# A transformer block on one Trainium2 core: loads, splits and engine orders of the opening rearranged

**Profiler page.** How to read it: one execution, slowest core, us unless ns; L and a number is a source line. 1 busy time by engine, 2 the same in 40 slices (tenths; PEclk the granted TensorE clock), 3 DMA queues, 4 the chain that set the end, 5 groups by cost and what they waited for, 6 DMA issues and landing times.

```text
span 219.4 us, 4833 instructions
## 1 busy us (share of the span) xinstructions
PE 173.9 (79%) x1764; PEld 139.0 (63%) x1764; DVE 148.9 (68%) x262; ACT 105.2 (48%) x170; POOL 147.5 (67%) x313
## 2 busy tenths in 40 slices
PE   5394837285787698999899989998996997889853
PEld 5293736274766477868786868696865775646532
DVE  1799959979589549976986698579669657023121
ACT  1714532134546356547664757465554645647210
POOL 7597779961399777992898299739968466164400
PEclk9859999978899799999999999999999999999965
DMA  5439999149999905581759095717560010010101
GB/s 162 139 76 249 183 175 197 34 109 140 152 193 170 157 12 102 74 142 33 127 86 136 8 140 90 114 45 99 110 93 0 4 51 0 9 48 3 48 0 48
DMA packets 24445, 20.60 MB, mean 94 GB/s; under 512 B 2589, under 2 KB 24166, under 8 KB 24422
## 3 DMA queue, kind: packets, MB, share of 16 engines
q1 hardware_dynamic: 23024, 19.18, 51.7%
q10 hardware_dynamic: 1398, 1.12, 1.7%
HBM read 3.22 MB, written 2.10 MB: 24 GB/s over the span
## 4 chain that ended last, share of the span: by engine, by line
PE 29%; POOL 28%; DVE 15%; ACT 8%; issue 7%; DMA 6%; SPq 3%; ACTq 2%; POOLq 0%; DVEq 0%
POOL probs L418 10%; DVE row_max L735 7%; PE bankA L991 6%; PE pso L965 3%; PE bankA L1060 3%; DMA q_stack<-max_rows 3%; POOL y L436 3%; POOL xs L430 3%; DMA k_stack<-k_parts 3%; SPq L304 3%; PE pso L971 3%; POOL k_parts L247 3%; POOL xs L426 3%; POOL q_parts L247 2%; ACT probs L522 2%
## 5 line engine op out<-in xcount | busy, mean ns | idle before, releaser
L418 POOL TENSOR_SCALAR_AFFINE_SELECT probs<-probs 128x256 f32<-128x256 f32 x128 | 51.5, 433 | 30.5 <-ACT probs L522 30.5
L735 DVE TENSOR_REDUCE row_max<-ps 128x4 f32<-128x1024 f32 (+1 forms) x48 | 58.2, 1216 | 13.6 <-PE ps L919 7.4
L522 ACT ACTIVATE probs<-ps 128x1024 f32<-128x1024 f32 x48 | 49.0, 1021 | 24.1 <-PE ps L940 18.2
L923 PE MATMUL ps<-k_stack,q_stack 96*128 96x128 bf16 x128 | 18.7, 223 | 3.8 <-DVE row_max L735 3.5
L940 PE MATMUL ps<-q_stack,k_stack 99*128 99x256 bf16 x128 | 19.9, 278 | 2.1 <-DMA q_stack<-max_rows 2.1
L783 DVE TENSOR_TENSOR o_sum<-bankB,o_masked 128x272 f32<-128x272 f32 x16 | 7.0, 438 | 18.0 <-PE bankB L1038 18.0
L925 PE MATMUL ps<-k_stack,q_stack 125*128 125x128 bf16 x128 | 18.6, 222 | 0.0
L796 DVE TENSOR_TENSOR y<-bankA,y 128x512 f32<-128x512 f32 x8 | 5.5, 691 | 19.0 <-PE bankA L1060 19.0
L965 PE MATMUL pso<-probs,v_sb 128*32 128x256 f32 x256 | 17.8, 397 | 0.0
L1060 PE MATMUL bankA<-wo_sb,oT 128*128 128x256 f32 x64 | 17.7, 425 | 0.0
L242 POOL TENSOR_SCALAR q_parts<-q_rest 128x256 bf16<-128x256 f32 x16 | 6.2, 402 | 14.8 <-DVE q_rest L765 14.8
(11 more groups left out here) (147 smaller groups left out, 422.8 us busy)
## 6 DMA issues: line engine op xcount, KB each, us to landing
q_stack<-q_parts SPq DMA_DIRECT2D x48, 128.0 KB
k_stack<-k_parts SPq DMA_DIRECT2D x48, 128.0 KB
x_all<-in_L_attn_x_dram SPq DMA_DIRECT2D x8, 256.0 KB, 4.7
out_dram<-y SPq DMA_DIRECT2D x8, 256.0 KB, 2.6
k_stack<-fixed_k SPq DMA_DIRECT2D x4, 256.0 KB, 6.9
q_stack<-fixed_q SPq DMA_DIRECT2D x4, 256.0 KB, 8.4
y<-in_L_attn_Wqkv_dram ACTq DMA_DIRECT2D x3, 256.0 KB, 4.0
wo_sb<-in_L_attn_Wo_dram ACTq DMA_DIRECT2D x1, 256.0 KB, 4.5
```

The lines of the kernel that those rows point to most:

```text
L418: ins = pool.affine_select(out=v[:, h:h + 2], in_=v[:, h:h + 2], compare_op=ALU.is_ge, fill=0.0, base=0, pattern=[[0, 2], [1, P]], channel ...
L522: act.activation(probs[:, i, :], ps2[:], ACT.Exp, scale=SCALE).then_inc(exp_done, 1)
L735: dve.tensor_reduce(dst, src, AX_X, ALU.max).then_inc(max_done, 1)
L923: pe.matmul(ps[:, h * S:h * S + P], q_stack[0:PROD, s, hh, P:S], k_stack[0:PROD, s, hh, 0:P], start=True, stop=True)
```

**Timings so far.**

| | before |
|---|---|
| time, median of 2 | 223.2 us |
| profiled execution: its own time, and its span | 221.09 us, 219.4 us |
| PE busy | 173.9 us (79%) |
| DVE busy | 148.9 us (68%) |
| POOL busy | 147.5 us (67%) |
| ACT busy | 105.2 us (48%) |
| mean granted TensorE clock | 0.941 |
| DMA, moved in all | 20.60 MB, 94 GB/s on average |

**Task.**

```python
xn = layernorm(x)                                  # x: (8, 256, 256) f32
kqv = (xn @ Wqkv + bqkv).reshape(b, s, 3, 16, 16)
q, k, v = kqv[:, :, 0], kqv[:, :, 1], kqv[:, :, 2]
scores = einsum('bsnh,btnh->bnst', k, q) / sqrt(16)
scores = triu(scores) + -10000.0 * tril(ones, k=-1)
attn = softmax(scores, axis=2)
att = einsum('bnkq,bknh->bqnh', attn, v).reshape(b, s, 256) @ Wo + bo
xq = clip(xn / in_scale, -448, 448).astype(float8_e4m3fn) * in_scale
out = x + att + xq @ (w8 * w8_scale).T
```

**Change tried.** All of x is loaded ahead: batches 1 to 4 before anything else but batch 0 and the biases, 5 to 7 behind the blocks of batch 0. The fixed rows are finished on GpSimd before the weights are split, go into stack 0 by the same DMAs as before, and are copied from stack 0 into the other stacks. The split of the query-and-key weights goes in two halves, the query's first; the projection of batch 0 begins with the product of the two high halves. The DMA of the maxima is issued by ScalarE in place of SyncE. The fill of `v_sb` with ones moves from GpSimd to VectorE. The moments of batches 5 to 7 and the Newton steps of their inverse roots are spread over n = 0 and n = 1. More idle transposes run on TensorE in the opening. Some other operations of the prologue change places. The loop is otherwise the same.

```diff
 def load_fixed(s):                                    # SyncE
-    for dst, rows in ((k_stack, fixed_k), (q_stack, fixed_q)):
-        sp.dma_start(dst[PROD:P, s], rows[:].unsqueeze(1).to_broadcast([FIXED, H, S])).then_inc(fixed_landed[s], 16)
+    if s == 0:
+        for dst, rows in ((k_stack, fixed_k), (q_stack, fixed_q)):
+            sp.dma_start(dst[PROD:P, s], rows[:].unsqueeze(1).to_broadcast([FIXED, H, S])).then_inc(fixed_landed[s], 16)
+        return
+    sp.wait_ge(fixed_landed[0], fixed_done(0))
+    sp.wait_ge(no_rows_ready, 1)
+    sp.dma_start(k_stack[PROD:P, s], k_stack[PROD:P, 0]).then_inc(fixed_landed[s], 16)
+    sp.dma_start(q_stack[ROW_MASK:K_MAX, s], q_stack[ROW_MASK:K_MAX, 0]).then_inc(fixed_landed[s], 16)
+    sp.dma_start(q_stack[ROW_MAX:ROW_MASK, s], no_rows[:]).then_inc(fixed_landed[s], 16)
...
-            load_x(1)
+            for b in range(1, 5):
+                load_x(b)
             sp.wait_ge(fixed_ready, 1)
             load_fixed(0)
-            load_x(2)
-            load_x(3)
-            load_x(4)
             first_parts(0)
             other_parts(0)
+            for b in range(5, B):
+                load_x(b)
             load_fixed(1)
             first_parts(1)
             other_parts(1)
-            max_to_stack(0)
-            load_x(5)
+            load_fixed(2)
             first_parts(2)
-            load_fixed(2)
             other_parts(2)
-            load_x(6)
-            load_x(7)
             load_fixed(3)
             for n in range(LAST + 1):
...
-                if n + 1 < B:
-                    max_to_stack(n + 1)
...
+            for j in range(2):                            # GpSimd, behind the fixed rows
+                pool.wait_ge(wqk_ready, j + 1)
+                cols = slice(j * D, j * D + D)
+                for k in range(KT):
+                    ins = pool.tensor_tensor(wqk_lo[:, k, cols]..., wqkv_sb[:, k, cols]..., wqk_hi[:, k, cols]..., ALU.subtract)
+                ins.then_inc(wqk_lo_ready, 1)
             pool.wait_ge(wv_ready, 1)
             pool.tensor_tensor(wv_lo[:], ...).then_inc(wv_lo_ready, 1)
-            pool.memset(v_sb[:], 1.0).then_inc(v_ones_ready, 1)
+            split(pool, 0, "q", 2)
+            pool.memset(no_rows[:], 0.0).then_inc(no_rows_ready, 1)
...
                 causal(n, 0)                              # GpSimd, in the loop
                 causal(n, 1)
+                if n == 1:
+                    guess_std(pool, 3)
+                    newton(pool, 3)
                 if p < B:
                     split(pool, p, "q", 2)
+                if n == 1:
+                    newton(pool, 3)
+                    newton(pool, 3)
...
                 causal(n, 5)
-                if n == 0:
-                    inverse_std(pool, 3)
...
                 act.activation(max_rows[:], ...).then_inc(max_rows_ready, 1)
+                act.wait_ge(max_rows_ready, b + 1)        # ScalarE, in max_out
+                act.dma_start(q_stack[ROW_MAX:ROW_MASK, b % STACKS], max_rows[:]).then_inc(max_landed, 16)
...
+            dve.memset(v_sb[:], 1.0).then_inc(v_ones_ready, 1)   # VectorE, first of all
-            moments(0)
+            moments(0, stats_of(0))
...
             def project_qk(b, qk):                        # TensorE
-                pe.wait_ge(xT_lo_ready, b + 1)
+                products = ((wqk_lo, xT_hi), (wqk_hi, xT_lo), (wqk_hi, xT_hi))
+                if b == 0:
+                    products = products[::-1]
+                    pe.wait_ge(wqk_ready, j + 1)
+                    pe.wait_ge(xT_ready, 1)
+                else:
+                    pe.wait_ge(xT_lo_ready, b + 1)
...
-            for _ in range(18):
+            for _ in range(24):
                 pe.transpose(ps1[:, 0:P], ident[:], ident[:])
...
-            pe.wait_ge(wqk_lo_ready, 1)
+            keep_warm(6)
             project_qk(0, "q")
             project_qk(0, "k")
             pe.wait_ge(wv_lo_ready, 1)
             project_v(0)
+            keep_warm(8)
             transpose_x(1)
+            keep_warm(6)
             project_qk(1, "q")
```

More of the change, by code:

```diff
@@ L76, in stack_done, with fixed_done @@
     return 16 * (2 * BLOCKS * (use_of(b) + 1) + use_of(b))
+def fixed_done(s):
+    return 16 * (2 if s == 0 else 3)
 def slot(half, h):
@@ L189, in build @@
         fixed_landed = [sem(f"fixed{s}_landed") for s in range(STACKS)]
-        v_ones_ready = sem("v_ones_ready")
+        v_ones_ready, no_rows_ready = sem("v_ones_ready"), sem("no_rows_ready")
         b_ready, b_mm, b_col_ready = sem("b_ready"), sem("b_mm"), sem("b_col_ready")
@@ L248, in split @@
             ins.then_inc(s2, 1)
-        def inverse_std(eng, g):
[L253 to L268, removed]
-            eng.wait_ge(moments_ready, g + 1)
[L270 to L276, removed]
@@ new lines, in then, with of_group @@
+        def then(eng, g, ins):
+            rstd_steps[g] += 1
+            ins.then_inc(rstd_step[g], 1)
+            eng.wait_ge(rstd_step[g], rstd_steps[g])
+        rstd_steps = [0] * len(XG)
+        def of_group(g):
+            lo, hi = TB * XG[g][0], TB * XG[g][1]
+            return var_eps[:, lo:hi], rstd_a[:, lo:hi], rstd[:, lo:hi], std[:, lo:hi]
+        def inverse_std(eng, g):
+            v, a, r, s = of_group(g)
+            eng.wait_ge(root_ready, g + 1)
+            then(eng, g, eng.reciprocal(r, s))
+            then(eng, g, eng.scalar_tensor_tensor(out=a, in0=v, scalar=-0.5, in1=r, op0=ALU.mult, op1=ALU.mult))
+            then(eng, g, eng.tensor_tensor(a, a, r, ALU.mult))
+            then(eng, g, eng.scalar_tensor_tensor(out=r, in0=a, scalar=1.5, in1=r, op0=ALU.add, op1=ALU.mult))
@@ new lines, in guess_std, with newton @@
+        def guess_std(eng, g):
+            v, a, r, s = of_group(g)
+            eng.wait_ge(moments_ready, g + 1)
+            then(eng, g, eng.tensor_scalar(v, mean_var[:, TB * XG[g][0]:TB * XG[g][1], 1], EPS, None, ALU.add))
+            then(eng, g, eng.tensor_scalar(r.bitcast(I32), v.bitcast(I32), -0.5, float(0x5F3759DF), ALU.mult, ALU.add))
+        def newton(eng, g):
+            v, a, r, s = of_group(g)
+            then(eng, g, eng.tensor_tensor(a, r, r, ALU.mult))
+            then(eng, g, eng.tensor_tensor(a, a, v, ALU.mult))
+            then(eng, g, eng.tensor_scalar(a, a, -0.5, 1.5, ALU.mult, ALU.add))
+            then(eng, g, eng.tensor_tensor(r, r, a, ALU.mult))
@@ L320, in other_parts @@
                         to_stack(b, qk, which)
-            def max_to_stack(b):
-                wait(sp, max_rows_ready, b + 1)
-                sp.dma_start(q_stack[ROW_MAX:ROW_MASK, b % STACKS], max_rows[:]).then_inc(max_landed, 16)
             def store(b):
@@ L332, in _ @@
             sp.dma_start(bv_row[:], bqkv[2 * D:3 * D].rearrange("(m p) -> m p", p=P)).then_inc(b_landed, 16)
-            load_x(1)
+            for t, src in ((in_scale_bf[:], in_scale.partition_broadcast(P)),
+                           (w8_scale_f[:], w8_scale.partition_broadcast(P))):
+                sp.dma_start(t, src).then_inc(ffn_landed, 16)
+            for b in range(1, 5):
+                load_x(b)
             sp.wait_ge(fixed_ready, 1)
             load_fixed(0)
-            load_x(2)
-            load_x(3)
-            load_x(4)
             first_parts(0)
             other_parts(0)
+            for b in range(5, B):
+                load_x(b)
             load_fixed(1)
@@ L377, in _ @@
             pool.memset(fixed_q[:], 0.0)
-            pool.memset(no_rows[:], 0.0)
             link(pool.memset(fixed_k[:], 0.0))
@@ L390, in _ @@
             for j in range(MB):
[L391 to L398, removed]
                 pool.affine_select(out=tokens(fixed_q), in_=tokens(fixed_q), compare_op=ALU.not_equal, fill=G ** -j,
@@ L406, in _ @@
             ins.then_inc(fixed_ready, 1)
+            for j in range(2):
+                pool.wait_ge(wqk_ready, j + 1)
+                cols = slice(j * D, j * D + D)
+                for k in range(KT):
+                    ins = pool.tensor_tensor(wqk_lo[:, k, cols].rearrange("p (m d h) -> p m d h", m=KT, d=HD),
+                                             wqkv_sb[:, k, cols].rearrange("p (m h d) -> p m d h", m=KT, d=HD),
+                                             wqk_hi[:, k, cols].bitcast(F32).rearrange("p (m d h) -> p m d h", m=KT, d=HD), ALU.subtract)
+                ins.then_inc(wqk_lo_ready, 1)
             pool.wait_ge(wv_ready, 1)
             pool.tensor_tensor(wv_lo[:], wqkv_sb[:, :, 2 * D:], wv_hi[:].bitcast(F32), ALU.subtract).then_inc(wv_lo_ready, 1)
-            pool.memset(v_sb[:], 1.0).then_inc(v_ones_ready, 1)
+            split(pool, 0, "q", 2)
+            pool.memset(no_rows[:], 0.0).then_inc(no_rows_ready, 1)
             def causal(b, i):
@@ L476, in bias_parts @@
                 pool.tensor_tensor(out_bias[:], ob[:, 0], ob[:, 2], ALU.add).then_inc(out_bias_ready, 1)
-            split(pool, 0, "q", 2)
             round_x(0)
@@ L576, in ffn_out @@
```

(67 more changed lines are left out.)

**Predicted.** The opening, roughly 79 us, was taken to wait in turn for first projection, DMA and VectorE, the loop's 20.9 us period unchanged. 5 + 4 - 1.5 = 7.5 us, plus 1.5 us, gave 9 us off: 214 us, range 207.5 to 219.5 us.

**Effect.** Change in run time: +2.3%.

| | before | after |
|---|---|---|
| median of all runs | 222.65 us | 227.44 us |
| lowest and highest run | 220.36 and 224.11 us | 225.32 and 233.06 us |
| ratio to before, 95% interval | | 1.023, 1.017 to 1.029 |
| profiled execution: its time, its span | 221.09 us, 219.4 us | 224.03 us, 222.3 us |
| PE, DVE, POOL, ACT busy | 173.9, 148.9, 147.5, 105.2 us | 175.6, 147.6, 145.9, 106.5 us |

The change makes the kernel slower by about 2.3%. Executions of both kernels scatter by several microseconds, so the ratios here leave the disturbed ones out; and the profiled execution after is the shortest of its kernel, so the two traces show 2.9 us of the roughly 5 us.

A forecast was written before the change was run, and what follows sets the result against it.

The forecast's parts named there:

- from ScalarE's queue they should land in about 3 us: Opening: batch 1's maxima, waiting 7.30 us in SyncE's queue, would land in about 3 us if ScalarE issued them, worth 4 us.
- The issue of 0.84 us: ScalarE: it takes over issuing the maxima's rows, 0.84 us eight times, mostly in idle time.
- strongest way to slower: Loop: 0.84 us issues lengthen seven iterations (5.9 us), Newton steps and loads add 3 us: 229 us; slower by over 2%: 0.05.
- The first scores "about 6 us earlier": Opening: x and stack 0's fixed rows leave the full DMA stretch, 6.3 us at 203 GB/s, so first scores come earlier.
- 5 us get through: Opening: VectorE, busy 12.08 of 14.5 us and in the maxima after, lets perhaps 5 us of the earlier scores through.
- The term of 4 us: Opening: gain from batch 1's maxima landing sooner from ScalarE's queue, with the earlier x leaving that stretch too.
- The prediction's aside that the earlier x leaves that stretch too: Opening, wait for batch 1's maxima: x loaded earlier no longer moves there, given as support for the 4 us gain.
- The Newton steps, 1.5 us on the chain: Middle of n = 1: GpSimd gets Newton steps there, costing perhaps 1.5 us on the chain.
- 1.5 us for a warmer clock and cheaper copies: Added gain of 1.5 us for a warmer TensorE clock and cheaper copies of the fixed rows.
- the 2 us forecast: First projection: with high halves multiplied first it needs only the transposed x, its results expected 2 us earlier.

**Why the prediction was wrong.**

The prediction was 214 us, a gain of 9 us; the kernel took 227.44 us against 222.65 us, ratio 1.023.

The main cause of the result is that ScalarE issues the maxima's rows. With those rows alone put back on SyncE, and everything else of the change kept, the kernel took 219.63 us, 0.990 of the kernel before (0.978 to 1.002) in place of 1.023 (1.017 to 1.029). The traces with the rows on ScalarE and on SyncE differ by 6.2 us (222.3 and 216.1 us), of which 4.8 us lie ahead of x_lo of batch 4, the low part of its transposed input, and 1.3 us behind x_lo of batch 7. Put into the old kernel alone, ScalarE's issue let the second scores of batch 0 start at 52.79 us in place of 48.43 us; the kernel's ratio was 1.020 (1.007 to 1.033), but the medians of all executions differed by only 0.5%.

- **The step that failed: "from ScalarE's queue they should land in about 3 us", worth 4 us.** The prediction took the 7.30 us that batch 1's rows needed in the old kernel for waiting in SyncE's queue, which another queue would avoid. From ScalarE's queue the rows of batch 0 took 12.19 us, and those of batch 1 5.43 us. In the old kernel SyncE had stood waiting until the rows of batch 0 were ready; DMA ran empty at about 41 us, and the rows, issued at 44.67 us, had landed by 48.43 us. Without that wait SyncE had already issued the fixed rows of stack 2 and nine of the twelve blocks of batch 2 when ScalarE's issue of the rows ended (41.4 us), and DMA was full. The section "Issuing engines are not separate DMA queues" of the Trainium skill's page "DMA: Bandwidth & Descriptors" says that DMAs from any engine run on the same DMA engines, and that issuing from several saves only the issuing time; the 12.19 us agree. The DMA queues of the changed kernel (packets, MB, share of 16 engines), from 40.52 to 48.76 us and from there to 51.36 us, where q1 is SyncE's and q10 ScalarE's:

```profile
q1 hardware_dynamic: 996, 1.24, 109.3%
...
q1 hardware_dynamic: 429, 0.39, 110.0%
q10 hardware_dynamic: 51, 0.02, 8.6%
```

  For 8.25 us none of the rows' pieces moved, while 1.24 MB from SyncE's queue did; then all of them moved within 2.6 us. When the rows were issued, about 1.6 MB that SyncE had issued had not moved yet (an estimate: the sizes of its issues less the bytes of its queue's packets). The same reading of the other traces in which ScalarE issued: the first piece moved 1.4 us after the issue where nothing was outstanding (the tail), 2.2 to 2.6 us after it with about 0.3 MB outstanding (most of the loop), 3.35 us with 0.7 MB (ScalarE's issue put into the old kernel alone), and 7.2 us with 1.3 MB (ScalarE issuing for batches 0 and 1 only). So ScalarE's queue is not slow in itself: the rows wait for most of what SyncE issued ahead of them, and with no wait in its program SyncE issued far ahead. What stays open is why holding SyncE back once did not help more: with ScalarE issuing and SyncE waiting until the maxima of batch 0 were ready, the first piece moved after 4.5 us (about 0.5 MB outstanding) and the second scores no longer waited for the rows, but the first scores of batch 1 came 3.3 us later than with SyncE issuing them, and the kernel stayed at 225.5 us (1.029).
- **The issue of 0.84 us, "mostly in idle time".** Right for the loop, whose period stayed at 20.9 us, wrong for the tail. There ScalarE's copy of the attention output waits behind the issue, and that copy is on the chain. The waits on ScalarE's copy of the maxima in the changed kernel:

```profile
who waited for it (us, times):
  ACT o_raw L561: 6.0, 7
```

  That is 0.86 us each time, in seven batches; in the loop GpSimd and TensorE hide it, and in the tail the chain meets it twice. With SyncE issuing every batch's rows the tail, from x_lo of batch 7, took 76.6 us, in the changed kernel 77.9 us. This loss was in the prediction's strongest way to slower, but placed in the loop, where it did not occur; that its 229 us lies near the 227.44 us measured is luck.
- **The first scores "about 6 us earlier", of which 5 us get through.** They came 3.75 us earlier (27.19 in place of 30.94 us), because the first block was issued at 12.79 us in place of 17.23 us; from there to the first scores it took 14.4 us, no less than before (13.7 us). The prediction divided the bytes of x and of the fixed rows by the stretch's mean of 203 GB/s; DMA moved 304 GB/s between 17 and 20 us of the old kernel, while x came in, and 131 GB/s between 16 and 22 us of the changed one, with the blocks alone, so x was cheaper to move than it was priced, and the blocks dearer. The maxima's rows were ready 4.15 us earlier, so VectorE let the gain through as thought; but the first scores of batch 1 came at 45.03 us in place of 44.16 us, with batches 5 to 7 of x now ahead of that batch's blocks. So the 5 us did not get through, with either queue: with the rows on SyncE the second scores of batch 0 started at 48.95 us, and with SyncE issuing for batches 0 and 1 only at 46.62 us, in place of 48.43 us. In the old kernel (timeline):

```profile
48.43 0.60 PE L940 MATMUL ps<-q_stack,k_stack 99*128 99x256 bf16 x4
...
54.01 0.69 DVE L756 TENSOR_TENSOR xT_lo<-bankC,xT_hi 128x512 fp32r<-128x512 f32 x1
```

- **The term of 4 us was there, but not through the other queue.** With the rows on SyncE x_lo of batch 3 came at 55.27 us in place of 54.01 us, and x_lo of batch 4 at 74.59 us in place of 79.48 us: what was won lies between the two, where the old kernel's chain waits 7.30 us for batch 1's rows. With SyncE issuing them in the changed order it was 4.2 us from their issue (66.11 us) to the second scores of batch 1, in place of 7.4 us, with about 0.3 MB of SyncE's outstanding in place of 0.8 MB (estimated as above). The prediction's aside that the earlier x leaves that stretch too names this cause.
- **The Newton steps, 1.5 us on the chain.** Between x_lo of batches 4 and 5 the stage grew by 2.2 us. With the moments back in n = 0 the kernel took 226.77 us (1.035), no better: n = 0 grew by 1.0 us for the 1.3 us that n = 1 lost.
- **1.5 us for a warmer clock and cheaper copies.** The first projection did run at a granted clock of 1.00 and was shorter: the query's products ended at 11.85 us in place of 14.31 us, about the 2 us forecast. The copies were hardly cheaper: by the packets of the two traces the fixed rows and the rows of maxima took 13.9 us of the 16 DMA engines' time in place of 14.8 us, and the blocks 99.1 us in place of 95.9 us; SyncE's queue in all took 51.5% of 222.3 us in place of 51.7% of 219.4 us, 114 and 113 us.

The traces of the old and the changed kernel differ by 2.9 us, of which the stage of the Newton steps is 2.2 us and the tail 0.8 us; up to x_lo of batch 4 the 5.2 us lost by x_lo of batch 3 and the 5.3 us won behind it nearly cancel. The rest of the 5 us between the medians is not in them. Over the changed kernel's executions the mean granted clock goes from 0.949 (224.03 us) to 0.909 (233.06 us). Two variants in which ScalarE issued, one with SyncE held back once and one with the moments back in n = 0, had the clock granted at 0.91 and 0.83 between 180 and 200 us, where the changed kernel's trace has 1.00, and took 80.3 and 81.4 us from x_lo of batch 7 in place of 77.9 us. That the rest was lost in this way is likely and was not shown.

**What to carry to other kernels.**

A wait in a DMA-issuing engine's program can be a throttle: before it is removed, ask what that engine will issue in its place, and which small, urgent transfer will then find DMA full. A second queue does not make a transfer urgent; time it from issue to the instruction that needs it, under the load it will meet. And an issue moved onto a compute engine must be priced where that engine is on the chain, which here was the tail and not the loop.

**What was not expected of the hardware.**

- The 128 KB block transfers of batch 0 came with the DMA share full in both kernels, but at 153 GB/s in the changed kernel (12.80 to 27.20 us) and 203 GB/s in the old one (16.50 to 31.00 us, with x and fixed rows among them). Full DMA is not one rate: with the blocks alone it was 131 GB/s (16 to 22 us, changed kernel), while x came in 304 GB/s (17 to 20 us, old kernel). Why the blocks move at less than half of that was not tried.
- Copying the fixed rows in 8 KB rows from another stack saved little DMA time over sending them in 512-byte pieces: a piece of 8 KB took 703 ns in the changed kernel and one of 512 B 48 ns in the old one (medians), 44 ns for each 512 B against 48 ns.
- A small transfer from a second queue can wait for most of 12 us. The section "Queues, rings and completion order" of the Trainium skill's page "DMA: Bandwidth & Descriptors" says that each DMA engine takes turns between the queues packet by packet, by which the rows should have been let in between the blocks; that none of their pieces moved for 8.25 us does not look like it. The section "Why a DMA increments its semaphore by 16 and not by 1" of the same page says that the number of DMA engines must divide the slowest dimension of both sides, which would give these rows, 48 partitions to 3, three engines (an estimate from that rule). The changed kernel's trace shows 51 packets for the rows, 48 of 512 B and three of 4 B, which fits three engines that each end with one small write.
